# A macaron transformer layer on eight cores: a third staging buffer for the ternary weight passes, and projection weights converted in steps twice as large

### What does this kernel compute?

```python
def _quantize(W):
    gamma = jnp.mean(jnp.abs(W))
    return jnp.clip(jnp.round(W / (gamma + EPS)), -1.0, 1.0)
def _L0_ffn_ref(x, W1, b1, W2, b2):
    Wq1 = _quantize(W1)
    Wq2 = _quantize(W2)
    h = jax.nn.relu(jnp.einsum('bsd,fd->bsf', x, Wq1) + b1)
    return jnp.einsum('bsf,df->bsd', h, Wq2) + b2
...
x = x + 0.5 * ffn(layernorm(x))
x = x + attention(layernorm(x))    # Wq, Wk, Wv, Wo; 64-key blocks and 16 global keys
x = x + 0.5 * ffn(layernorm(x))
```

### Which lines change?

W1 is staged in three buffers instead of two, the third being `vaug` seen as f32; for this, W2's first loads also name `wst2` among what they write. The projection weights go through the whole of `vaug` in 8 steps of 2 MB, in place of 16 steps of 1 MB through its halves.

```diff
@@ -781,16 +781,17 @@
             writes=["xgres"], sem="xg")
         ln(xres[0], "xres0", True)
 
+        w1stages = [wstage[0], wstage[1], vaug.bitcast(F32)[:]]
         for c in range(NCH):
-            stg = wstage[c % 2]
+            stg = w1stages[c % 3]
             src = w1t[c * 128:(c + 1) * 128, :]
-            dma(lambda e, stg=stg, src=src: e.dma_start(stg, src), writes=[f"wst{c % 2}"],
-                sem=f"stg{c % 2}")
+            dma(lambda e, stg=stg, src=src: e.dma_start(stg, src), writes=[f"wst{c % 3}"],
+                sem=f"stg{c % 3}")
             em.op("vector",
                   lambda e, stg=stg, c=c: e.tensor_reduce(
                       gacc1[:, c:c + 1], stg, axis=AX.X, op=ALU.add,
                       apply_absolute_value=True),
-                  reads=[f"wst{c % 2}"], writes=["gacc1"])
+                  reads=[f"wst{c % 3}"], writes=["gacc1"])
         em.op("tensor", lambda e: e.matmul(SA[0:1, 0:NCH], onescol[:], gacc1[:],
                                            start=True, stop=True),
               reads=["gacc1", "onescol"], writes=bk(0))
@@ -815,29 +816,29 @@
               writes=["nthrc"])
 
         for c in range(NCH):
-            stg = wstage[c % 2]
+            stg = w1stages[c % 3]
             src = w1t[c * 128:(c + 1) * 128, :]
             ia, ib = (2 * c) % 3, (2 * c + 1) % 3
             ta, tb = tmps3[ia], tmps3[ib]
             dma(lambda e, stg=stg, src=src: e.dma_start(stg, src),
-                reads=[f"w1q{c % 2}"], writes=[f"wst{c % 2}"], sem=f"stg{c % 2}")
+                reads=[f"w1q{c % 3}"], writes=[f"wst{c % 3}"], sem=f"stg{c % 3}")
             em.op("vector",
                   lambda e, stg=stg, ta=ta: e.tensor_scalar(
                       ta, stg, thrc[:, 0:1], None, ALU.is_gt),
-                  reads=[f"wst{c % 2}", "thrc"], writes=[f"tmp{ia}"] + TMPAL[ia])
+                  reads=[f"wst{c % 3}", "thrc"], writes=[f"tmp{ia}"] + TMPAL[ia])
             em.op("vector",
                   lambda e, stg=stg, tb=tb: e.tensor_scalar(
                       tb, stg, nthrc[:, 0:1], None, ALU.is_lt),
-                  reads=[f"wst{c % 2}", "nthrc"], writes=[f"tmp{ib}"] + TMPAL[ib])
+                  reads=[f"wst{c % 3}", "nthrc"], writes=[f"tmp{ib}"] + TMPAL[ib])
             em.op("vector",
                   lambda e, ta=ta, tb=tb: e.tensor_tensor(ta, ta, tb, ALU.subtract),
-                  reads=[f"tmp{ia}", f"tmp{ib}"], writes=[f"tmp{ia}", f"wst{c % 2}done"])
+                  reads=[f"tmp{ia}", f"tmp{ib}"], writes=[f"tmp{ia}", f"wst{c % 3}done"])
             dst = bass.AP(w1q_s.tensor, c * 128 * 512,
                           [[512, 128], [NCH * 128 * 512, 8], [1, 512]])
             em.op("scalar",
                   lambda e, ta=ta, dst=dst: e.dma_start(
                       dst, ta.rearrange("p (jg r) -> p jg r", jg=8)),
-                  reads=[f"tmp{ia}"], writes=["w1q_s", f"w1q{c % 2}"],
+                  reads=[f"tmp{ia}"], writes=["w1q_s", f"w1q{c % 3}"],
                   sem="w1qs", batch=True)
 
         vaug32 = vaug.bitcast(F32)
@@ -850,7 +851,7 @@
                            [[D, 128], [128 * D, 2], [1, D]])
             dma(lambda e, stg=stg, srcw=srcw: e.dma_start(
                 stg.rearrange("p (c e) -> p c e", c=2), srcw),
-                writes=[f"w2stg{i % 2}"], sem=f"stg2{i % 2}")
+                writes=[f"w2stg{i % 2}", "wst2"], sem=f"stg2{i % 2}")
             em.op("vector",
                   lambda e, stg=stg, i=i: e.tensor_reduce(
                       gacc2[:, i:i + 1], stg, axis=AX.X, op=ALU.add,
@@ -928,27 +929,28 @@
         ffn2(xres[0], "xres0", True)
 
 
-        for qi in range(16):
-            name, win, wscr, scale = [("q", wqt, wq_s, 0.125), ("k", wkt, wk_s, 1.0),
-                                      ("v", wvt, wv_s, 1.0), ("o", wot, wo_s, 1.0)][qi // 4]
-            qr = qi % 4
-            stg = vstg[qi % 2]
-            isl = qi % 3
-            outb = tmps3[isl][:, 0:2048]
-            srcw = bass.AP(win.tensor, (qr * 2) * 128 * D,
-                           [[D, 128], [128 * D, 2], [1, D]])
-            em.op("scalar", lambda e, stg=stg, srcw=srcw: e.dma_start(
-                stg.rearrange("p (c i) -> p c i", c=2), srcw),
-                writes=[f"w2stg{qi % 2}"], sem=f"stg2{qi % 2}")
-            em.op("scalar",
-                  lambda e, scale=scale, stg=stg, outb=outb: e.activation(
-                      outb, stg, AF.Copy, scale=scale),
-                  reads=[f"w2stg{qi % 2}"], writes=[f"tmp{isl}"] + TMPAL[isl])
-            em.op("scalar",
-                  lambda e, wscr=wscr, qr=qr, outb=outb: e.dma_start(
-                      bass.AP(wscr.tensor, qr * 2048, [[8192, 128], [1, 2048]]),
-                      outb),
-                  reads=[f"tmp{isl}"], writes=[f"{name}_s"], sem="qkvs")
+        qi = 0
+        for name, win, wscr, scale in (("q", wqt, wq_s, 0.125), ("k", wkt, wk_s, 1.0),
+                                       ("v", wvt, wv_s, 1.0), ("o", wot, wo_s, 1.0)):
+            for half in range(2):
+                srcw = bass.AP(win.tensor, (half * 4) * 128 * D,
+                               [[D, 128], [128 * D, 4], [1, D]])
+                isl = qi % 3
+                slot = tmps3[isl]
+                em.op("scalar", lambda e, srcw=srcw: e.dma_start(
+                    vaug32[:].rearrange("p (c i) -> p c i", c=4), srcw),
+                    writes=["w2stg0", "w2stg1"], sem="stg20")
+                em.op("scalar",
+                      lambda e, scale=scale, slot=slot: e.activation(
+                          slot, vaug32[:], AF.Copy, scale=scale),
+                      reads=["w2stg0", "w2stg1"],
+                      writes=[f"tmp{isl}"] + TMPAL[isl])
+                em.op("scalar",
+                      lambda e, wscr=wscr, half=half, slot=slot: e.dma_start(
+                          bass.AP(wscr.tensor, half * 4096, [[8192, 128], [1, 4096]]),
+                          slot),
+                      reads=[f"tmp{isl}"], writes=[f"{name}_s"], sem="qkvs")
+                qi += 1
 
         em.op("vector", lambda e: e.engine_nop(),
               writes=["xb", "sq", "wst0", "wst1", "tmp0", "tmp1",
```

### What does the profiler show before the change?

How to read it: one execution, slowest core, us unless ns; L and a number is a source line. 1 busy time by engine, 2 the same in 40 slices (tenths; PEclk the granted TensorE clock), 3 DMA queues, 4 the chain that set the end, 5 groups by cost and what they waited for, 6 DMA issues and landing times.

```text
span 2270.9 us, 22495 instructions; the slowest of 8 cores (2252.4 to 2270.9 us)
## 1 busy us (share of the span) xinstructions
PE 1547.2 (68%) x8676; PEld 727.8 (32%) x8676; DVE 548.0 (24%) x746; ACT 425.1 (19%) x597; POOL 84.8 (4%) x68
## 2 busy tenths in 40 slices
PE   1003125930894698797956987979569969796698
PEld 0001002410344243343533432435424324354243
DVE  4663552000224300202043002020430020204300
ACT  1001002212213230311222302112223021122230
POOL 0000000000003000000030000000200000003000
PEclk7556667965895899898967997989679989896799
DMA  5877887774113044342220443422204444222044
GB/s 172 287 272 238 260 253 218 231 205 162 37 56 94 19 148 152 126 148 75 75 75 13 152 151 117 145 91 75 75 1 148 150 135 144 90 75 75 0 148 148
DMA packets 219776, 297.31 MB, mean 131 GB/s; under 512 B 6420, under 2 KB 194838, under 8 KB 217368
## 3 DMA queue, kind: packets, MB, share of 16 engines
q1 hardware_dynamic: 188056, 253.93, 35.3%
q10 hardware_dynamic: 31616, 41.95, 5.9%
HBM read 262.31 MB, written 33.55 MB: 130 GB/s over the span
## 4 chain that ended last, share of the span: by engine, by line
PE 55%; DMA 23%; DVE 10%; ACT 6%; issue 3%; POOL 2%; SPq 0%; ACTq 0%; DVEq 0%; POOLq 0%
PE PSB L386 17%; PE PSB L341 15%; PE PSB L458 10%; PE PSB L477 5%; DMA w1b<-w1q_s 4%; DMA w2q_s<-xsq 3%; PE PSB L740 3%; DMA vaug<-w2t 3%; POOL psb L593 2%; ACT xsq L211 2%; PE SA L218 2%; DMA vaug<-wkt 2%; DMA h<-w1t 2%; DMA xres<-xfm 1%; DMA vaug<-wqt 1%
## 5 line engine op out<-in xcount | busy, mean ns | idle before, releaser
L341 PE MATMUL PSB<-xhat,w1b 128*128 128x512 bf16 x2048 | 480.5, 396 | 147.4 <-DMA w1b<-w1q_s 118.5
L386 PE MATMUL PSB<-h,w2b 128*128 128x512 bf16 x2048 | 457.2, 381 | 7.9 <-DMA w2b<-w2q_s 5.7
L341 PEld LDWEIGHTS PSB<-xhat,w1b 128*128 128x128 bf16 x2048 | 202.9, 101 | 405.6 <-issue 191.3
L386 PEld LDWEIGHTS PSB<-h,w2b 128*128 128x128 bf16 x2048 | 195.9, 98 | 251.9 <-issue 27.0
L346 ACT ACTIVATE h<-PSB,b1s 128x512 bf16<-128x512 f32 x256 | 175.9, 687 | 530.9 <-PE PSB L341 300.5
L397 DVE SCALAR_TENSOR_TENSOR xres<-PSB,xres 128x512 f32<-128x512 f32 x64 | 44.3, 692 | 869.7 <-PE PSB L391 776.4
L458 PE MATMUL PSB<-xhat,pjb 128*64 128x512 bf16 x1024 | 230.9, 390 | 11.9 <-DVE xhat L263 11.9
L218 PE MATMUL SA<-xsq,onesmean 128*1 128x512 bf16 x96 | 41.3, 608 | 195.1 <-ACT xsq L211 195.1
L458 PEld LDWEIGHTS PSB<-xhat,pjb 128*64 128x64 bf16 x1024 | 115.0, 112 | 127.4 <-issue 24.5
L211 ACT ACTIVATE xsq<-xres 128x4096 bf16<-128x4096 f32 x12 | 43.4, 3616 | 470.5 <-DMA xres<-xfm 222.1
L477 PE MATMUL PSB<-pjb,xhat 128*64 128x512 bf16 x512 | 112.9, 382 | 4.1 <-DVE vaug L484 4.1
(11 more groups left out here) (121 smaller groups left out, 954.3 us busy)
## 6 DMA issues: line engine op xcount, KB each, us to landing
w1b<-w1q_s SPq DMA_DIRECT2D x64, 1024.0 KB, 6.9
w2b<-w2q_s SPq DMA_DIRECT2D x64, 1024.0 KB, 6.3
h<-w1t SPq DMA_DIRECT2D x16, 2048.0 KB, 8.5
vaug<-w2t SPq DMA_DIRECT2D x32, 1024.0 KB, 6.9
pjb<-wk_s SPq DMA_DIRECT2D x10, 1024.0 KB, 5.9
xres<-xfm SPq DMA_DIRECT2D x8, 1024.0 KB, 7.9
pjb<-wq_s SPq DMA_DIRECT2D x8, 1024.0 KB, 10.9
pjb<-wv_s SPq DMA_DIRECT2D x8, 1024.0 KB, 5.9
```

Of the source, the lines that this page charges most:

```text
L341: lambda e, lhs=lhs, c=c, pview=pview: e.matmul(pview, lhs, xhat[:, c * T:(c + 1) * T], start=(c == 0), stop=(c == NCH - 1)),
L386: lambda e, buf=buf, c2=c2, pview=pview: e.matmul(pview, buf[:, c2 * 128:(c2 + 1) * 128], h[:, c2 * T:(c2 + 1) * T], start=(c2 == 0), stop ...
```

### How fast was the old version?

| | us |
|---|---|
| median of 2 runs | 2272.33 |
| profiled execution, its time | 2272.42 |
| its span (slowest core) | 2270.9 |
| spans of the 8 cores | 2252.4 to 2270.9 |
| TensorE busy, share of the span | 1547.2 (68%) |
| VectorE busy | 548.0 (24%) |
| ScalarE busy | 425.1 (19%) |
| TensorE busy in 95 to 187 us | 0.00 |
| TensorE busy in 490 to 562 us | 0.00 |
| last matmul of the first tile's second product starts | 474.0 |
| DMA share in 187 to 268 us | 0.83 |
| chain that ended last: TensorE, DMA, VectorE | 55%, 23%, 10% |

### Did it help?

New time over old: 0.995, so faster.

The changed kernel took 2265.59 us (median of 23 runs), the kernel before 2277.48 us (median of 22 runs); the ratio is 0.995, 95% interval 0.9932 to 0.9969. That is about 11 us less (0.005 x 2277), between 7 and 15 us. The ratio leaves out runs in which one die ran at a lower clock, which the medians contain.

The account below looks back on a forecast made before the run. Weight preparation was taken as a chain over transfers with TensorE mostly idle, the rest as bound by TensorE and unchanged. The terms -38 + 12 - 3 = -29 us led to 2245 us, range 2228 to 2264 us.

Parts of the forecast that it names:

- projection weights: Before the main loop: 16 steps of 10.0 us become 8 of 14.0 us, about 122 us instead of 160, 38 us gained.
- W2's first pass: Before the main loop: loads also writing wst2 wait for the load before to land; 12 us lost on the chain.
- W1's passes: Before the main loop: the third buffer keeps a further load in flight in the first pass; 3 us gained.
- 90 had been put down: Projection weights: each 2 MB load estimated at 10 us, about 2.5 us more for four steps.
- four of them: Projection weights: four steps share the DMA with the second product's weights, about 2.5 us more for each load.
- the 3.2 us of gaps put down: Projection weights: 0.4 us of gaps in each of the 8 steps of 14.0 us.
- 5 us for a load with another in flight: W2's first pass before the change: 16 loads from 187 to 268 us, about 5 us each.
- 5.8 us for one alone: W2's first pass after the change: loads one at a time, about 5.8 us each.

### Why was the prediction right in direction and too high in size?

The prediction was a gain of about 27 us, to 2245 us, with nothing below 8 us of gain in its range of 2228 to 2264 us. The kernel gained about 11 us, to 2265.59 us. Its sum was 38 us gained on the projection weights, 12 us lost on W2's first pass and 3 us gained on W1's passes. The effects that it named all appeared, on the path that sets the end. What failed is the size of two terms: the gain on the projection weights was 28.7 us and not 38, and the loss on W2's first pass 18 to 19 us and not 12. With 4.6 us on W1's passes the sum is then 14 us in place of 29 in the profiled executions, beside the 11 us (7 to 15) of the whole kernel. Besides, the prediction started from the median of two runs, 2272.33 us, where 22 runs gave 2277.48 us; this moves the time by 5 us and not the gain.

**The main cause of the small gain.** Converting the projection weights in 8 steps took about 29 us off the path (159.2 to 130.5 us), and the name `wst2`, put on every load of W2's first pass, put about 19 us back (81.0 to 100.4 us). Each such load then waited for the landing of the one before, since both write that name, although they fill different halves of the buffer. With the name left on the first load only, and all else as changed, the pass fell back to 81.2 us and the ratio to the kernel before went from 0.995 to 0.988. With the projection steps alone the ratio was 0.989 (2248.91 us), and with the third buffer and the name on every load, but the projection steps of before, 1.0092. Only the first load needs the name: all are issued by one queue in the order of the program, so whatever holds the first holds the others. So the time that was forecast, 2245 us, is near what the change gives without the repeated name (2247.26 us in the profiled execution); that the two agree is chance, since the forecast took 38 us gained and 12 us lost, and that kernel gained 26.5 us (159.2 to 132.7) and lost nothing (81.0 and 81.2).

**Projection weights: predicted 38 us, measured 28.7 us.** That the step count sets this stretch was right: load, scale and next load are strictly in turn on ScalarE's queue, and with 8 steps whose 2 MB were fetched by two loads of 1 MB each the stretch took 130.1 us, no longer than with single loads. The prediction put the new stretch at 122 us. On the slowest core it was 131.1 us (416.8 to 547.9). The eight loads sum to 94.0 us where 90 had been put down: the last three, which have only the store of the step before beside them, took 9.5 to 9.8 us (10 was assumed), but the first five, which share the DMA with weight loads for TensorE, averaged 13.0 us (9.1 to 16.0) where 12.5 was taken for four of them. The four were right, at 12.3 us; the fifth, which took 16.0 us, was left out. It ran beside the last of these loads and two loads of the finished query weights for the next product. The second product was slowed in turn: it took 81.4 us in place of 75.4 us, and in it TensorE waited 10.7 us for weights in place of 5.9 us (means of 8 cores). That stayed off the path, since the projection weights were ready only some 50 us later. The scales are 29.0 us as predicted. What was left out is the end: the scales and loads leave 8.1 us (131.1 - 94.0 - 29.0) against the 3.2 us of gaps put down, and 3.9 us of it are the last store of 1 MB, which has to land before the layernorm may write over its source.

Where the gain comes from can be read on the slowest cores, 29.4 us in all (160.5 to 131.1): the loads sum to 118.7 us in 16 pieces before and to 94.0 us in 8 after, the scales to 30.7 and 29.0 us, and gaps with the last store take 11.0 and 8.1 us. The 1 MB loads at the end of the 16-step version took 6.1 us, each beside a store of 0.5 MB, and the 2 MB loads 9.6 us, beside a store of 1 MB. So doubling a step adds 3.5 us, and about 2.6 us (6.1 - 3.5, an estimate) belong to a step's load whatever its size; that, saved eight times, is 21 of the 24.7 us that the loads lost. The Trainium skill, "DMA: Bandwidth & Descriptors", section on the anatomy of one DMA, gives about 2.0 us of fixed cost for each transfer, measured on GpSimd's path. These loads come from ScalarE's queue, with a store beside them, and give 2.6 us, so for this kernel the measurement is the one to use.

**W2's first pass: predicted 12 us lost, measured 18 to 19 us.** The wait for the landing before was read correctly from the diff. What failed is the difference between two spacings, 5 us for a load with another in flight and 5.8 us for one alone. The 5 us held the last sum of 2.3 us and the threshold, about 2.1 us, once in 16 loads; the 5.8 us held no such thing. Without them the loads came every 4.8 us before ((81.0 - 4.4) / 16; 4.85 us from the first issue) and every 6.0 us in the changed kernel ((100.4 - 4.4) / 16). Twice 0.2 us over 16 loads is 6.4 us, nearly the whole miss. On the slowest core of the changed kernel seven of the 16 loads landed in 4.8 to 5.1 us; the first took 11.0 us beside two reloads of W1, and two more took 6.4 and 7.1 us beside a reload. Three others took 6.3 to 7.4 us with no other load or store of this core beside them, and why is open. The mean busy share of the DMA engines fell from 0.83 in this stretch before to 0.65, as the window of the changed kernel from 184 to 285 us shows (busy us of TensorE, its weight loads, VectorE, ScalarE and GpSimd, then granted clock, DMA share, GB/s):

```profile
184.00:285.00 101.00, 20.89 (x146) 9.86 (x146) 36.72 (x17) 7.68 (x18) 0.00 (x0) 0.58 0.65 218
```

**W1's passes: predicted 3 us gained, measured 4.6 us (3.6 us up to the first W2 issue).** The first pass gained 7.1 us, mostly at its start: three loads instead of two are issued during the layernorm, the first four sums run back to back, and five loads are left in place of six. These are bound by bandwidth, as predicted: they came to 6.9 us for each 2 MB (44.85 to 79.12 us), against 7.1 us before (44.89 to 87.64 us), and more in flight only makes each one longer (over both passes 10.2 and 15.2 us in the median, 8.5 us before). The second pass, bound by its stores, got 2.5 us longer (3.5 us from issue to issue). Its first store took 5.0 us in the kernel before, with no load in flight, and 9.8 us in the changed one, where the 2 MB load into the third buffer went on for 7.0 us beside it (means of 8 cores); the eight stores together took 3.4 us more. As the kernels with and without the third buffer tie at 0.988 and 0.989, this part decides nothing that the times can show.

### What carries over to other kernels?

A dependency name shared by all the loads of a rotation undoes the rotation: when a buffer is lent to another use, put the handover on the first transfer alone, provided that one queue issues all of them in order, and look in the trace whether loads to different buffers still overlap. Where a queue loads, computes and loads again in turn, count its round trips: pairing two of them gains the part of a load that does not depend on its size, whether as one larger transfer or as two in flight. Such gains show in full only when what ends the stretch (here the last store) and the traffic beside it are in the sum as well.

### What did the runs show that I had not expected?

- Two loads of 1 MB in flight against one at a time, on the same queue: one landed every 4.8 us against one every 6.0 us, although in the kernel before every load on the chain was followed by a sum of 2.3 us; the other load was under way meanwhile.
- Loads beside a store lengthened it: the first store of 1 MB in W1's second pass took 5.0 us with no load in flight and 9.8 us with a load of 2 MB beside it for 7.0 us (means of 8 cores). All three kernels with the third buffer show it (9.8 to 10.0 us), and none of the three without (5.0 us).
- A pair of 1 MB loads (9.6 us from the first issue to the last landing) was not slower than one load of 2 MB (9.5 to 9.8 us).
- The larger projection steps took bandwidth from TensorE's own weights: the second product beside them took 81.4 us in place of 75.4 us. In this kernel that costs nothing, since the projection weights end later still; where they end before it, part of the gain would be lost (not tried).
